# Attention outputs of a two-layer tower kept turned: sums spread by transfers, wide reciprocals, padded output weights

## The chip, the cores and the metric

The kernel runs on one core of one Trainium2 chip. Its time is the device time of one execution in microseconds (us). Single executions are also recorded by the hardware profiler; their times are what the rows below show.

## The reference

A token tower of two layers over 4 sequences of 1024 tokens with 192 features. Layer 0 is softmax attention with 12 heads of 16 features, then a mixture of 8 experts; layer 1 is a ReLU linear attention and a second mixture with a shared expert. The change touches the embedding, the attention of layer 0 and its close:

```python
h = take(weight.T, x, axis=0)                      # embedding, 4096 tokens x 192
xn = layernorm(h)
q, k, v = split(einsum('bnhd,hde->bnhe', heads(xn), W_qkv) + b_qkv)
scores = einsum('bihd,bjhd->bhij', q, k) / sqrt(192)
attn = einsum('bhij,bjhd->bihd', softmax(scores), v)
h = h + attn.reshape(b, n, 192) @ W_out + b_out
x2 = layernorm(h); route = softmax(x2 @ router_w + router_b)   # then the experts
```

## The kernel before

One program runs stage after stage; within a stage each engine (TensorE, VectorE, ScalarE, GpSimd, and SP for transfers) has its own list of instructions, and semaphores order them. A barrier stands between stages.

**embed_and_project** goes through 8 chunks of 512 tokens. GpSimd gathers rows of the table into `h`; VectorE normalises; TensorE turns the rows and multiplies them by the q, k and v weights. q and k are split into three bf16 parts: ScalarE makes the high part, VectorE the remainder (`remainder`), ScalarE the middle part, GpSimd subtracts for the low part (three subtractions for each chunk, L239). SP sends the parts of each chunk to DRAM (L257) and loads group 0's stacks back early.

**softmax_attention** handles 12 groups (4 sequences times 3 groups of 4 heads), each in 16 steps (two halves of 512 queries, 8 key tiles of 128). In a step TensorE computes scores for 4 heads into four PSUM banks, ScalarE exponentiates them (L661), and TensorE multiplies them by `v_ext` (L780): v padded to 32 columns per head, of which column 16 is 1, so row 32 s + 16 of the result holds the sum of head s. The row maxima that the exponent needs are computed a group ahead: 64 products per group go through a ring of three PSUM banks (`ring_full`, `ring_free`), and VectorE reduces each over 512 columns (`maximum`, L601). The order of ring units is written out by hand in `split_units` and `tail_units`: 4 maxima in each step, one group and six steps ahead, so that they run beside groups 0 to 9 whole and the first ten steps of group 10. The tail units use the same ring. Unit `rows` turns the row maxima in two halves; ScalarE negates them (L680), SP stores and reloads them into `q_rest`. Unit `out` handles a finished half of a group: ScalarE copies the accumulated outputs (`copy_out`, L666), TensorE turns them with four transposes (L766), ScalarE copies them to `turned` (L673), VectorE inverts the 16 sums of each token row (`invert`, L616: 4 tiles of tokens times 4 heads), GpSimd multiplies into `attn` (`divide`, L583). VectorE performs an inversion two steps of units after its place in the order.

Before the first group, row maxima of group 0 and of the first 6 steps of group 1 come another way: TensorE forms differences of two halves of the keys with negated keys `k_neg`, ScalarE takes their ReLU, VectorE joins and reduces (L623). ScalarE first negates the keys of groups 0 and 1 (L698), and waits for the loads of both. SP begins the stage with the loads of groups 1 and 2, 24 each. GpSimd clears `v_ext`, sets rows of ones, copies v, and makes constants for the router.

**close_attention** runs 8 chunks in a loop: GpSimd copies rows of `attn`, TensorE turns them, ScalarE copies them (`rows_ta`, `rows_tb`), TensorE multiplies by `wo_a` and `wo_b` (128 rows; 64 rows and one for the bias; L1012, L1013), VectorE adds to `h` (L932) and normalises into one of two buffers `x2`, which SP stores; TensorE turns `x2` and forms the router's logits. VectorE waits for the store of two chunks earlier before it writes `x2`. SP loads the expert weights at the start of this stage. `route` then builds one-hot tables in the space of `attn`.

Of the kernel before, what the change touches and what calls it, by code (L numbers as in the profile page):

```python
# [24 lines left out]
P = 128  # L25
# [156 lines left out]

def embed_and_project(nc, a, s):


    with ExitStack() as ctx:
        new_sem = s.semaphores

        def sb(name, shape, dt=F32):
# [22 lines left out]
               ("var", "std", "xn", "xt_ps", "xt", "v_ps", "high", "middle", "low")}  # L212
        two["sent"] = s.parts_sent
# [5 lines left out]
        def _(pool):  # L219
# [8 lines left out]
            for chunk in range(-GATHERED_AHEAD, NT // CT):  # L228
# [7 lines left out]
                for r in range(3 if chunk >= 0 else 0):  # L236
                    k, u = divmod(chunk, 2)
                    pool.wait_ge(two["middle"][u], START + 3 * k + r + 1)
                    nc.gpsimd.tensor_tensor(parts[:, u, r, 2, :], rest[:, u, r, :], parts[:, u, r, 1, :],  # L239
                                            ALU.subtract).then_inc(two["low"][u], 1)  # L240

        @block.sync
        def _(sp):
# [5 lines left out]
            for b in range(B):  # L249
                for u in range(2):  # L250
                    sp.wait_ge(two["low"][u], START + 3 * (b + 1))
                    cols = slice(u * CHUNK, (u + 1) * CHUNK)
                    for r, (src, which, row) in enumerate(((slice(0, P), 0, 0), (slice(0, P), 1, 0),
                                                           (slice(0, DB), 0, P), (slice(DB, P), 1, P))):
                        n = src.stop - src.start
                        dst = s.qk_parts[which, :, bass.ds(b * D + row, n), cols]
                        sp.dma_start(dst.rearrange("c r t -> r c t"),  # L257
                                     parts[src, u, min(r, 2), :, :]).then_inc(two["sent"][u], 16)
                    early = 2 * b + u - 3
                    if early == 0:  # L260
                        for w in range(2):
                            sp.wait_ge(two["sent"][w], START + 64)
                    if 0 <= early < 4:
                        load_stack(sp, s, 0, 0, early // 2, early % 2)

        @block.vector
        def _(dve):
# [20 lines left out]
            def remainder(c, r):  # L288
# [3 lines left out]
                dve.wait_ge(two["low"][u], START + 3 * k)  # L292
# [6 lines left out]
            for c in range(CHUNKS):  # L299
                following = norm(c + 2) if c + 2 < CHUNKS else None  # L300
                remainder(c, 0)
                remainder(c, 1)
                if following:
                    normalise(c + 2, *following)
                remainder(c, 2)

# [100 lines left out]
def softmax_attention(nc, a, s):  # L407
# [10 lines left out]
    with ExitStack() as ctx:  # L418
# [5 lines left out]
        ps, v_nat, attn = s.psum, s.v_nat, s.attn  # L424
# [5 lines left out]
        IT = HALF // P  # L430
# [6 lines left out]
        max_rows = sb("max_rows", [HD, NG, 2, P], BF16)  # L437
        inv = sb("inv", [P, 2, IT, GH])
        turned = sb("turned", [P, 2, HALF])
# [5 lines left out]
        def per_group(name):  # L445
# [7 lines left out]
        inv_done, out_done, v_init, ones_row, constants = (  # L453
            new_sem("sa_" + n) for n in ("inv_done", "out_done", "v_init", "ones_row", "constants"))
# [31 lines left out]
        def tail_units(n, st):  # L486

            tail = []
            if st == 1 and n > 0:
                tail.append(("out", n - 1, 1))  # L490
            if st == TB + 1:
                tail.append(("out", n, 0))
            if st == STEPS - AHEAD + 1 and n + 1 < GROUPS:
                tail += [("rows", n + 1, 0), ("rows", n + 1, 1)]
            if st == STEPS - 1 and n == GROUPS - 1:
                tail.append(("out", n, 1))
# [3 lines left out]
        order = [u for n, st in steps for u in split_units(n, st) + tail_units(n, st)]  # L500
# [11 lines left out]
        def load_max(sp, g, b):  # L512

            sp.dma_start(max_dram[g].rearrange("(u k) t -> k u t", u=2), max_rows[:, g, :, :]).then_inc(max_stored[g], 16)
# [7 lines left out]
        def _(sp):  # L522
            for g in range(1, NG):
                load_stacks(sp, s, 0, g)
            for dst, src in s.out_loads(a, 0):
                sp.dma_start(dst, src).then_inc(s.out_weights, 16)
            s.semaphores.make_ready(sp)
            sp.wait_ge(rows_taken, START + 2)
            load_max(sp, 0, 0)
            for n in range(GROUPS - 1):  # L530
                b, g = divmod(n, NG)
                for u in range(2):
                    sp.wait_ge(*taken(("rows", n + 1, u)))
                load_max(sp, (n + 1) % NG, (n + 1) // NG)
# [5 lines left out]

        @block.gpsimd
        def _(pool):
            s.semaphores.clear_past()
            nc.gpsimd.memset(v_ext[:], 0.0).then_inc(v_init, 1)
            pool.wait_ge(v_init, START + 1)
            nc.gpsimd.memset(v_ext[:, :, :, :, HD:HD + 1], 1.0).then_inc(v_init, 1)
# [31 lines left out]
            def divide(n, half):  # L578
                b, g = divmod(n, NG)
                pool.wait_ge(inv_done, START + 2 * n + half + 1)  # L580
                heads = turned[:, half, :].rearrange("p (i s w) -> p i s w", s=GH, w=W)
                dst = attn[:, b * TB + half * IT:b * TB + (half + 1) * IT, g * GD:(g + 1) * GD]
                nc.gpsimd.tensor_tensor(dst.rearrange("p i (s d) -> p i s d", s=GH), heads[:, :, :, 0:HD],  # L583
                                        inv[:, half].unsqueeze(3).to_broadcast([P, IT, GH, HD]), ALU.mult
                                        ).then_inc(out_done, 1)

            for n in range(NG):
                extend_v(n)
            router_constants()
            for n in range(GROUPS):  # L590
                for half in range(2):
                    divide(n, half)
                if n + NG < GROUPS:
                    extend_v(n + NG)

        @block.vector
        def _(dve):
# [14 lines left out]
            def invert(n, half):  # L612

                dve.wait_ge(*taken(("out", n, half)))
                heads = turned[:, half, :].rearrange("p (i s w) -> p i s w", s=GH, w=W)
                nc.vector.reciprocal(inv[:, half], heads[:, :, :, HD]).then_inc(inv_done, 1)  # L616
# [19 lines left out]
            combine_at = {min(newest[n] + SLOTS, place[("rows", n, 0)]): n for n in newest}  # L636
            invert_at = {place[u] + 2 * PER: u[1:] for u in order if u[0] == "out"}
            for i, unit in enumerate(order):
                if i in combine_at:
                    n = combine_at[i]  # L640
                    combine(n, [taken(order[j]) for j in range(newest[n] - SLOTS + 1, newest[n] + 1)
                                if order[j][0] == "max"])
                if unit[0] == "max":
                    maximum(unit, *turn(i))
                if i in invert_at:
                    invert(*invert_at[i])
            for i, out in invert_at.items():
                if i >= len(order):
                    invert(*out)

        @block.scalar
        def _(act):
# [11 lines left out]
            def copy_out(n, half):  # L664
                act.wait_ge(pv_done[n % NG], START + STEPS * (n // NG) + TB * (half + 1))
                nc.scalar.copy(out_t[:, half, :], ps[:, OUT, :]).then_inc(out_copied[half], 1)  # L666

            def take_turned(n, half, r, k):

                act.wait_ge(ring_full[r], START + k + 1)  # L670
                if n > 0:
                    act.wait_ge(out_done, START + 2 * n + half - 1)
                nc.scalar.copy(turned[:, half, :], ps[:, 4 + r, :]).then_inc(ring_free[r], 1)  # L673

            def take_rows(n, u, r, k):
# [4 lines left out]
                nc.scalar.activation(max_rows[:, n % NG, u, :], ps[0:HD, 4 + r, 0:P], ACT.Identity, scale=-1.0  # L680
# [2015 lines left out]
```

## Time and profile before

| | us |
|---|---|
| three timed runs | 1649.63, 1644.98, 1642.12 |
| median | 1644.98 |
| profiled execution: its time, its span | 1634.06, 1632.4 |
| TensorE busy over the span | 1446.0 (89%) |
| VectorE busy | 1004.4 (62%) |
| ScalarE busy | 745.6 (46%) |
| GpSimd busy | 380.1 (23%) |
| mean granted TensorE clock | 0.932 of full |

Times in the views are counted from the first instruction. A stretch's row gives, for each engine, the busy time and the instructions in it, then the granted clock of TensorE as a share of 2.4 GHz, the share of the DMA engines and the GB/s. In a timeline a row is one instruction or a run of equal ones, and the bracket behind it is how long its engine sat idle before it and what ended that. PE is TensorE, PEld its weight loads, DVE VectorE, ACT ScalarE, POOL GpSimd, SPq the queue of transfers.

The embedding ends at about 96 us, the differences at 142, the attention at 649, the close at 727; the rest of the span (routing, experts, layer 1) is not edited except for names, semaphores and one wait in `route`.

### The profile page before, as it was taken

Reading aid. Unit: us, or ns where it says so; the run is one execution under the profiler, and the core shown is the slowest. Engines: PE = TensorE matmul, PEld = TensorE weight load, DVE = VectorE, ACT = ScalarE, POOL = GpSimd, SP = SyncE. Lnnn points to the kernel's source line nnn. Section 1 sums busy time; section 2 is a strip of 40 time slices with the busy share of each in tenths; the row PEclk is TensorE's granted clock in tenths of the full one; section 3 lists DMA queues with packets and bytes.
Section 4 is the critical chain, followed back from the end, with each engine's and each line's share of the span. In section 5 each row is a group of like instructions: output and inputs, shape, how many; then the busy total and the mean of one; then the engine's idle time right before and its main releaser. Section 6 shows DMA issues by size and latency. Waiting matters only on the chain. (4 is left out here: it accounts for less than half of the span.)

```text
span 1632.4 us, 32648 instructions
## 1 busy us (share of the span) xinstructions
PE 1446.0 (89%) x11416; PEld 911.8 (56%) x11417; DVE 1004.4 (62%) x2356; ACT 745.6 (46%) x1148; POOL 380.1 (23%) x430
## 2 busy tenths in 40 slices
PE   5757999999999998875999957999988779999997
PEld 3421332332323322774999925677775459999984
DVE  6637999999999960465443365745534744444437
ACT  3546777777777787222333221221123323333331
POOL 6650000000000000102445350000000226666640
PEclk9878999999999999686999978999899879999999
DMA  2560111111111000811111130000001501111126
GB/s 85 170 182 2 40 40 40 39 38 32 37 33 37 28 1 31 231 49 54 41 46 46 39 97 5 11 11 11 20 11 63 131 13 58 58 58 58 57 70 208
DMA packets 67242, 93.16 MB, mean 57 GB/s; under 512 B 12245, under 2 KB 52376, under 8 KB 66120
## 3 DMA queue, kind: packets, MB, share of 16 engines
q1 hardware_dynamic: 54856, 66.67, 13.9%
q0 software_dynamic: 12288, 25.18, 5.3%
q8 instruction: 62, 1.02, 0.3%
q14 instruction: 36, 0.29, 0.1%
HBM read 61.82 MB, written 29.98 MB: 56 GB/s over the span
## 5 line engine op out<-in xcount | busy, mean ns | idle before, releaser
L601 DVE TENSOR_REDUCE sa_half_max<-psum 128x1 f32<-128x512 f32 x680 | 424.6, 683 | 30.8 <-PE psum L756 29.7
L661 ACT ACTIVATE sa_probs<-psum 128x1024 f32<-128x1024 f32 x384 | 372.1, 1021 | 71.3 <-PE psum L740 69.5
L780 PE MATMUL psum<-sa_probs,sa_v_ext 128*32 128x512 f32 x1536 | 205.4, 607 | 0.6 <-ACT sa_probs L661 0.6
L1738 PE MATMUL psum<-ex_xt,ex_w_a 128*128 128x128 f32 x1504 | 183.8, 280 | 0.0
L1608 DVE TENSOR_TENSOR ex_g<-ex_silu,psum 128x384 f32<-128x384 f32 (+1 forms) x112 | 67.1, 599 | 182.3 <-PE psum L1738 180.4
L1738 PEld LDWEIGHTS psum<-ex_xt,ex_w_a 128*128 128x128 f32 x1504 | 173.1, 193 | 6.9 <-issue 0.2
L756 PEld LDWEIGHTS psum<-k_main,q_main 64*128 64x128 bf16 x680 | 45.8, 93 | 190.8 <-DVE sa_half_max L601 142.3
L736 PE MATMUL psum<-q_main,k_main 64*128 64x512 bf16 x768 | 147.8, 382 | 4.7 <-DVE sa_half_max L623 2.2
L1481 POOL DMA_INDIRECT ex_x<-x_tokens,ex_tokens x112 | 109.8, 981 | 175.6 <-PE psum L1715 154.8
L740 PE MATMUL psum<-q_rest,k_rest 33*128 33x512 bf16 x768 | 147.5, 381 | 0.0
L1572 ACT ACTIVATE ex_silu<-psum 128x384 f32<-128x384 f32 (+1 forms) x112 | 59.3, 529 | 189.6 <-PE psum L1738 189.6
L756 PE MATMUL psum<-k_main,q_main 64*128 64x512 bf16 x680 | 142.6, 385 | 0.0
L1748 PE MATMUL psum<-w_e_down,ex_g 128*128 x752 | 140.7, 327 | 0.0
L583 POOL TENSOR_TENSOR attn<-sa_turned,sa_inv 128x256 f32<-128x256 f32 x24 | 14.9, 622 | 513.6 <-DVE sa_inv L616 513.6
L1494 POOL DMA_INDIRECT y_rows<-ex_y,ex_to_rows x112 | 116.3, 1038 | 43.0 <-issue 26.2
L1748 PEld LDWEIGHTS psum<-w_e_down,ex_g 128*128 128x128 f32 x752 | 119.7, 190 | 0.3 <-issue 0.2
L1729 PE MATMUL psum<-ex_xt,ex_w_b 64*128 64x128 f32 x1504 | 101.1, 283 | 1.3 <-ACT ex_xt L1566 1.3
L1729 PEld LDWEIGHTS psum<-ex_xt,ex_w_b 64*128 64x128 f32 x1504 | 90.2, 191 | 14.1 <-issue 11.9
L1624 DVE COPY ex_w_a<-w_e_up_a 128x768 f32 (+1 forms) x112 | 68.5, 612 | 28.3 <-issue 25.1
L1232 POOL TENSOR_TENSOR sh_work<-sh_work 128x512 f32<-128x512 f32 x6 | 11.1, 1852 | 309.8 <-ACT sh_work L1292 298.8
L1578 ACT COPY ex_w_b<-w_e_up_b 128x384 f32 (+1 forms) x112 | 61.6, 550 | 34.7 <-issue 29.5
L736 PEld LDWEIGHTS psum<-q_main,k_main 64*128 64x128 bf16 x768 | 37.8, 95 | 54.6 <-ACT sa_probs L661 24.8
(307 smaller groups left out, 2144.8 us busy)
## 6 DMA issues: line engine op xcount, KB each, us to landing
attn<-y_rows SPq DMA_DIRECT2D x24, 384.0 KB, 4.2
qk_parts<-qk_split SPq DMA_DIRECT2D x16, 384.0 KB, 3.2
q_main<-qk_parts SPq DMA_DIRECT2D x96, 64.0 KB, 2.2
k_main<-qk_parts SPq DMA_DIRECT2D x96, 64.0 KB, 2.2
x_tokens<-x SPq DMA_DIRECT2D x16, 384.0 KB, 2.6
qk_parts<-qk_split SPq DMA_DIRECT2D x16, 192.0 KB, 4.0
q_rest<-qk_parts SPq DMA_DIRECT2D x48, 64.0 KB, 2.2
k_rest<-qk_parts SPq DMA_DIRECT2D x48, 64.0 KB, 2.2
```

What stands on the lines that cost most here:

```text
L601: nc.vector.tensor_reduce(half_max[:, n % NG, hd, qt, half:half + 1], ps[:, 4 + r, :], AX.X, ALU.max).then_inc(ring_free[r], 1)
L661: nc.scalar.activation(probs[:, st % 2, 2 * pair:2 * pair + 2, :], ps[:, 2 * pair:2 * pair + 2, :], ACT.Exp, scale=SCALE0).then_inc(exp_do ...
L736: nc.tensor.matmul(ps[:, 2 * pair + odd, :], k_main[rows, g, pair, keys], q_main[rows, g, pair, queries], start=True, stop=False)
L740: last = nc.tensor.matmul(ps[:, 2 * pair + odd, :], k_rest[rows, g, pair, keys], q_rest[rows, g, pair, queries], start=False, stop=True)
L756: last = nc.tensor.matmul(ps[:, 4 + r, :], q_main[rows, g, hd // 2, qt * P:(qt + 1) * P], k_main[rows, g, hd // 2, half * 512:(half + 1) * ...
L780: last = nc.tensor.matmul(ps[hd * W:(hd + 1) * W, OUT, :], v_ext[:, g, kt, hd, :], probs[:, st % 2, hd, :], start=(kt == 0), stop=(kt == T ...
L1481: pool.indirect_dma_start(out=x[:, u, :], out_offset=None, in_=x_tokens, in_offset=bass.IndirectOffsetOnAxis(ap=tokens[:, 2 * buf + u:2 * ...
L1494: pool.indirect_dma_start(out=y_rows, out_offset=bass.IndirectOffsetOnAxis(ap=to_rows[:, u:u + 1], axis=0), in_=y[:, u, :], in_offset=None ...
L1624: nc.vector.tensor_copy(w_a[:, u], up_a[:, :, bass.ds(e, 1), :].rearrange("p w o f -> p w (o f)")).then_inc(w_a_done, 1)
L1729: last = nc.tensor.matmul(ps[:, bank + u, cols], w_b[rows_of, u, cols], xt[rows_of, u, v, :], start=(c == 0), stop=False, skip_group_check ...
L1738: last = nc.tensor.matmul(ps[:, bank + u, c * P:(c + 1) * P], w_a[:, u, v, c * P:(c + 1) * P], xt[:, u, v, :], start=False, stop=True, ski ...
L1748: last = nc.tensor.matmul(ps[:, PS_Y + u, 0:D], g[:, u, c * P:(c + 1) * P], w.down(u, c), start=(c == 0), stop=(c == FC - 1))
```

## The change

- **Outputs stay turned.** `v_ext` has ones in columns 16 to 31 of each head's 32, so the sum appears in 16 rows beneath each head's 16 outputs. The `out` ring units, their transposes, `turned` and `inv` go. SP copies, with four transfers for each half, the 16 rows of sums of each head beside its outputs (`spread_sums`); VectorE takes the reciprocal of all of `sums`, 128 x 512, in place; GpSimd multiplies `out_t` by it, 128 x 512, into `turned_rows`, which lies in `attn` for one half of a sequence and in `v_nat` for the other.
- **Padded output weights.** `wo_t` holds for each group of 4 heads the 16 rows of weights of each head at rows 32 s, zeros between. A tile of tokens takes three products instead of two. The bias is added to `h` by GpSimd during the attention.
- **Close.** No copy and turn of rows; the loop is written out; normed rows go into `attn` instead of a double buffer; projections run one chunk ahead in four banks.
- **Row maxima** are turned in one transpose of 32 columns instead of two of 16, and the unit stands ahead of the last two maxima of its step.
- **Start of attention.** ScalarE negates group 1's keys only before the sixteenth difference.
- **Embedding.** VectorE takes the third subtraction of each chunk, one chunk later (`last_low`); the last chunk's send moves into the attention, behind group 1's loads.

```diff
-                for r in range(3 if chunk >= 0 else 0):
+                for r in range(2 if chunk >= 0 else 0):          # GpSimd, embedding
...
+            def last_low(c):
+                k, u = divmod(c, 2)
+                dve.wait_ge(two["middle"][u], START + 3 * k + 3)
+                nc.vector.tensor_tensor(parts[:, u, 2, 2, :], rest[:, u, 2, :], parts[:, u, 2, 1, :],
+                                        ALU.subtract).then_inc(two["last_low"][u], 1)
...
                 remainder(c, 0)
+                if c:
+                    last_low(c - 1)
                 remainder(c, 1)
...
-            for g in range(1, NG):
-                load_stacks(sp, s, 0, g)
-            for dst, src in s.out_loads(a, 0):
+            load_stacks(sp, s, 0, 1)
+            send_parts(sp, s, B - 1, 1)
+            load_stacks(sp, s, 0, 2)
+            sp.wait_ge(wo_clear, START + 1)
+            for dst, src in s.turned_out_loads(a):
                 sp.dma_start(dst, src).then_inc(s.out_weights, 16)
+            sp.dma_start(bias[:], a["w0_out"][D:D + 1, :].partition_broadcast(P)).then_inc(bias_loaded, 16)
...
+            def spread_sums(n, half):
+                sp.wait_ge(out_copied[half], START + n + 1)
...
+                for hd in range(GH):
+                    first = hd * W
+                    sp.dma_start(sums[first:first + HD, half, :], out_t[first + HD:first + 2 * HD, half, :]
+                                 ).then_inc(sums_spread[half], 16)
...
+            for n in range(GROUPS):
+                if n:
+                    spread_sums(n - 1, 1)
+                    load_next(n - 1)
+                spread_sums(n, 0)
+                if n + 1 < GROUPS:
+                    sp.wait_ge(*taken(("rows", n + 1)))
+                    load_max(sp, (n + 1) % NG, (n + 1) // NG)
+            spread_sums(GROUPS - 1, 1)
...
-                nc.gpsimd.tensor_tensor(dst.rearrange("p i (s d) -> p i s d", s=GH), heads[:, :, :, 0:HD],
-                                        inv[:, half].unsqueeze(3).to_broadcast([P, IT, GH, HD]), ALU.mult
+                nc.gpsimd.tensor_tensor(s.turned_rows(2 * b + half)[:, g, :], out_t[:, half, :], sums[:, half, :], ALU.mult
                                         ).then_inc(out_done, 1)
...
-                nc.vector.reciprocal(inv[:, half], heads[:, :, :, HD]).then_inc(inv_done, 1)
+                dve.wait_ge(sums_spread[half], START + 4 * 16 * (n + 1))
+                nc.vector.reciprocal(sums[:, half, :], sums[:, half, :]).then_inc(inv_done, 1)
...
+            invert_after = {(n + 1, 4): (n, 1) for n in range(GROUPS)} | {(n, TB + 4): (n, 0) for n in range(GROUPS)}
...
-                for unit in split[2:] + tail_units(n, st):
+                for unit in tail_units(n, st) + split[2:]:
...
+            def project_out(c):                                   # TensorE, close
...
+                        for g in range(NG):
+                            last = nc.tensor.matmul(dst, rows_t[:, g, toks], wo_t[:, g, :], start=(g == 0),
+                                                    stop=(g == NG - 1))
...
+            project_out(0)
+            for c in range(CHUNKS):
+                if c + 1 < CHUNKS:
+                    project_out(c + 1)
+                transpose_x2(c)
+                compute_logits(c)
```

## Rows read from the trace of the kernel before

**Rows 1.** Stretches: length, busy us (instructions) of PE, PEld, DVE, ACT, POOL; clock; DMA.

```profile
220.00:270.00 50.00, 48.62 (x386) 14.73 (x386) 46.79 (x79) 39.37 (x46) 2.42 (x4) 1.00 0.12 33
...
600.00:650.00 50.00, 45.27 (x350) 9.49 (x346) 1.37 (x5) 43.47 (x50) 3.25 (x5) 1.00 0.02 4
```

**Rows 2.** VectorE's waits from 170 to 600: us in total, times, longest.

```profile
DVE sa_half_max L601 <- PE psum L756: 21.9, 30, 0.9
```

**Rows 3.** Groups by line and shape: count, busy us, mean ns, idle before.

```profile
L601 DVE TENSOR_REDUCE sa_half_max<-psum 128x1 f32<-128x512 f32 x680 | 424.6, 683 | 30.8 <-PE psum L756 29.7
...
L132 DVE RECIPROCAL ra_tmp<-ra_tmp 128x4 f32<-128x4 f32 x16 | 2.8, 178 | 0.5
...
L1338 DVE RECIPROCAL ro_total<-ro_total 128x32 f32<-128x32 f32 x2 | 0.7, 352 | 0.1
...
L239 POOL TENSOR_TENSOR qk_split<-ep_rest,qk_split 128x512 bf16<-128x512 f32 x24 | 27.5, 1161 | 21.3 <-ACT qk_split L337 21.1
```

**Rows 4.** Timeline of one group's middle: start, us, instruction, idle before.

```profile
302.69 0.69 DVE L601 TENSOR_REDUCE sa_half_max<-psum 128x1 f32<-128x512 f32 x1 [0.65 <-PE psum L756]
...
307.70 0.24 DVE L616 RECIPROCAL sa_inv<-sa_turned 128x16 f32<-128x16 f32 x1
...
308.73 1.07 PE L780 MATMUL psum<-sa_probs,sa_v_ext 128*32 128x512 f32 x8
308.84 3.80 DVE L601 TENSOR_REDUCE sa_half_max<-psum 128x1 f32<-128x512 f32 x6 [0.89 <-PE psum L756]
...
350.20 0.24 DVE L616 RECIPROCAL sa_inv<-sa_turned 128x16 f32<-128x16 f32 x1
```

**Rows 5.** Timeline of TensorE behind two waits of over 2 us.

```profile
141.68 0.61 PE L736 MATMUL psum<-q_main,k_main 64*128 64x512 bf16 x2 [2.18 <-DVE sa_half_max L623]
...
145.18 0.60 PE L736 MATMUL psum<-q_main,k_main 64*128 64x512 bf16 x2 [1.61 <-ACT sa_probs L661]
...
149.74 0.64 PE L736 MATMUL psum<-q_main,k_main 64*128 64x512 bf16 x2
...
1231.11 1.57 PE L1108 MATMUL psum<-sh_down,sh_work 128*128 128x192 f32 x8 [2.31 <-DVE sh_work L1128]
```

**Rows 6.** Stretches behind those two waits.

```profile
142.00:151.00 9.00, 7.39 (x34) 1.50 (x32) 2.30 (x4) 5.31 (x6) 0.00 (x0) 0.50 0.00 0
...
1231.00:1241.00 10.00, 8.03 (x40) 5.77 (x40) 6.11 (x24) 4.14 (x7) 0.00 (x0) 1.00 0.13 41
```

**Rows 7.** Timeline around the start of the attention, SP's queue and ScalarE.

```profile
93.20 2.73 SPq L257 DMA_DIRECT2D qk_parts<-qk_split  x4
...
102.20 1.82 SPq L170 DMA_DIRECT2D k_main<-qk_parts  x4
...
109.55 1.15 ACT L698 ACTIVATE sa_k_neg<-k_main 128x512 bf16<-128x512 bf16 x2 [11.72 <-DMA k_rest<-qk_parts]
...
120.31 0.40 SPq L526 DMA_DIRECT2D wr_b<-w_router  x1
```

**Rows 8.** Transfers by tile: count, KB each, median us to landing.

```profile
q_main<-qk_parts SPq DMA_DIRECT2D x96, 64.0 KB, 2.2
```

**Rows 9.** Timeline of the attention's end and the closing stage.

```profile
646.18 0.59 ACT L666 COPY sa_out_t<-psum 128x512 f32<-128x512 f32 x1 [1.19 <-PE psum L780]
...
648.52 0.62 POOL L583 TENSOR_TENSOR attn<-sa_turned,sa_inv 128x256 f32<-128x256 f32 x1 [12.80 <-DVE sa_inv L616]
...
685.40 0.18 DVE L128 RECIPROCAL ca_tmp<-ca_std 128x4 f32<-128x4 f32 x1 [6.33 <-DMA x_tokens<-x]
...
708.14 1.06 DVE L932 TENSOR_TENSOR h<-h,psum 128x384 f32 x2
...
713.35 0.49 PE L1012 MATMUL psum<-wo_a,ca_rows_ta 128*128 128x192 f32 x2
713.68 0.49 PE L1013 MATMUL psum<-wo_b,ca_rows_tb 65*128 65x192 f32 x2
...
714.47 1.01 DVE L932 TENSOR_TENSOR h<-h,psum 128x384 f32<-128x384 f32 x2
```

More of the change, by code:

```diff
@@ L249, in _ @@
             for b in range(B):
[L250 to L258, printed above, removed]
+                for u in range(2 if b + 1 < B else 1):
+                    send_parts(sp, s, b, u)
                     early = 2 * b + u - 3
@@ L635, in _ @@
             newest = {n: max(i for i, u in enumerate(order) if u[:2] == ("max", n)) for n in range(1, GROUPS)}
[L636 to L649, printed above, removed]
+            combine_at = {min(newest[n] + SLOTS, place[("rows", n)]): n for n in newest}
+            invert_after = {(n + 1, 4): (n, 1) for n in range(GROUPS)} | {(n, TB + 4): (n, 0) for n in range(GROUPS)}
+            for at in steps:
+                for unit in units(*at):
+                    i = place[unit]
+                    if i in combine_at:
+                        n = combine_at[i]
+                        combine(n, [taken(order[j]) for j in range(newest[n] - SLOTS + 1, newest[n] + 1)
+                                    if order[j][0] == "max"])
+                    if unit[0] == "max":
+                        maximum(unit, *turn(i))
+                if at in invert_after:
+                    invert(*invert_after[at])
+            invert(GROUPS - 1, 1)
         @block.scalar
@@ L882, in _ @@
             tokens = s.x_tokens[0].rearrange("(t p) d -> p t d", p=P)
-            with sp.Fori(0, B) as k:
-                for u in range(2):
-                    sp.wait_ge(two["x2"][u], START + k + 1)
-                    sp.dma_start(tokens[:, tiles_of((u, k)), :], x2[:, u]).then_inc(s.x_saved[u], 16)
-        def before(sem, u, k):
-            return (sem[1], START + k) if u == 0 else (sem[0], START + k + 1)
+            for c in range(CHUNKS):
+                sp.wait_ge(x2_done, START + c + 1)
+                sp.dma_start(tokens[:, tiles_of(c), :], attn[:, tiles_of(c), :]).then_inc(s.x_saved[c % 2], 16)
@@ L892, in _ @@
         @block.gpsimd
         def _(pool):
-            def take(u, k):
-                pool.wait_ge(two["rows_ps"][u], START + k)
-                pool.nop(nofuse=True)
-                nc.gpsimd.tensor_copy(rows[:, u], attn[:, tiles_of((u, k)), :]).then_inc(two["rows"][u], 1)
-                pool.wait_ge(two["rows"][u], START + k + 1)
-            def step(this, prev, nxt):
-                if nxt:
-                    take(*nxt)
-            take(0, 0)
             s.semaphores.clear_past()
-            pipeline(pool, B, lambda: None, step, lambda: None)
```

334 lines of the change are left out of this document (164 added, 170 removed).

## The prediction

> **What bounds the kernel now.** The change lies in the first 728 of 1632 us: embedding, softmax attention of layer 0, and the stage that closes it. I read the busy time by stretches first [rows 1]: in the attention's steady part VectorE is busy 46.8 of 50 us at a granted clock of 1.00, and in its last stretch (600 to 650) VectorE is nearly free and ScalarE is busy 43.5 of 50. TensorE shows 97% there, but a busy TensorE in this profile is not one at its peak, so I looked at who waits for whom [rows 2]: VectorE waits 30 times for TensorE's maxima in 430 us, 21.9 us in all. That is two times per output and once per row maxima: ten groups times two outputs plus ten times one. Everything else on VectorE is back to back: 64 reductions of 512 columns per group at 0.624 us (424.6 us busy over 680) [rows 3] are 39.9 of the 42.50 us between the same inversion of two groups [rows 4]. So VectorE sets the pace of ten of the twelve groups (those beside which maxima of a later group still run), and what is added to it there is paid in full.
>
> **The change, part by part.** All times are against the profiled execution, 1634.06 us with a span of 1632.4; the median of the three timed runs, 1644.98, is 10.9 above it, and I carry the difference over unchanged.
>
> *Inversions on VectorE.* Before, an output is turned first, so a reciprocal covers 16 sums per partition. Now it stays turned, the sums are spread over 16 partitions by transfers, and the reciprocal covers 512 columns. Reciprocals in the trace cost 178 ns for 4 elements and 352 for 32 [rows 3], and 0.24 us for the 16 now [rows 4]: (352 - 178) / 28 = 6.2 ns for each further element, a straight line. For 512: 178 + 508 x 6.2 = 3.33 us; I take 3.35. The nearest wide VectorE row is the 512-column reduction at 683 ns [rows 3]; that is the lower bound, and it would need the line to break. Twenty inversions stand between maxima ((n, step 12) for n = 0 to 9 and (n + 1, step 4) for n = 0 to 9): 20 x (3.35 - 0.25) = +62.0 us (bound below: 20 x 0.44 = +9).
> The Trainium skill ("VectorE: DVE Perf Modes", on the hardware budget of the 8-slice pipeline) says that a reciprocal is an iterative division with a repeat count of 8. Eight cycles at the page's 0.96 GHz would be 8.3 ns for each element, so 4.4 us by estimate and 21 us more in the sum; the rows show 6.2 ns, and I go by them.
>
> *Waits that go.* The 20 output turns (four transposes, a ring slot held until ScalarE has copied it) leave TensorE's order. Each costs VectorE a wait like the 0.65 us in [rows 4]: -13.0 us. The row maxima take one slot instead of two; the 0.89 us there become about 0.45, ten times: -4.5 us. With the reciprocals ahead of it VectorE finds its three slots full, so I put no other wait in their place. ScalarE loses 24 copies and 11 small ones; it is covered by VectorE except in the last stretch, where two copies are gone: -1 us.
>
> *TensorE stands still.* While VectorE inverts, the slots stay full. TensorE still has one group of products with v to do (1.07 us [rows 4]) and a maximum, then waits until the reciprocal and one reduction are past: 3.35 + 0.62 - 1.2 = about 2.75 us. A wait of 2.18 us before 141.68 was followed by a clock of 0.50 until about 151, 1.2 in place of 2.4 GHz; one of 2.31 before 1231.11 left it at 1.00 [rows 5, 6]. So half to three quarters of 20 waits should lower it; I take 12. At the half clock a step lasts 149.74 - 145.18 = 4.56 us against 4 x 0.624 = 2.50, so TensorE then sets the pace and each us at the low clock loses 1 - 2.50 / 4.56 = 0.45. In the row the low stretch lasted 10 us, but with another wait of 1.61 in it; here work is queued, and I take half, 5 us. 12 x 5 x 0.45 = +27 us (bounds: 0, and 20 x 10 x 0.45 = +90).
> The Trainium skill ("TensorE: Matmul & The Clock Gate", on psum-queue depth-cycling) says that short idle times between groups of matmuls, from cycling through PSUM slots, can swing the clock between its two levels. By it the term lies nearer its upper bound; the rows are divided.
>
> *Queues.* Spreading adds four transfers per output on SP. Four loads issue in 1.82 us [rows 7] and land in 2.2 [rows 8], so sums are spread 4.0 us after the copy, some 10 us (four steps) before VectorE asks. Behind them on SP stand the 24 loads of the next batch (about 11 us, no later than step 7) and the row maxima; neither is late. GpSimd's product grows from 256 to 512 columns, 0.62 to about 1.16 us by its 128x512 row [rows 3], with 20 us between. Clearing the padded weights and adding the bias to h are some 15 us on GpSimd before its first product is due. All at nothing; if the sums came late, VectorE would wait in order, ahead of all maxima.
>
> *Start of attention.* ScalarE now negates only group 0's keys first, and group 1's before difference 15. Before, it stood 11.72 us waiting for group 1's loads [rows 7] and VectorE's joins behind it. These loads are issued in 11 us, well before the fifteenth pair (1.3 us each). The two negations (1.15 us) now stand amid the differences. SP, done at 120.7 before [rows 7], gets a 2.7 us send and two loads more and is free near 125, as the row maxima's store is wanted at about 122; they still land before the last join. -11.7 + 1.15 = about -11 (bounds -12, -7).
>
> *Embedding.* GpSimd gives one of three subtractions per chunk (1.16 us) to VectorE (some 0.7 us, like a 512-wide reduction), which does it one chunk later, so each send leaves 1 to 3 us later; the last send (2.73 us [rows 7]) leaves the stage's end. Gathers come earlier, sends later: -1 (bounds -4, +4).
>
> *End of attention and the closing stage.* From the last output copy to the end of its division were 648.52 + 0.62 - 646.18 = 2.96 us [rows 9]. Now: copy 0.6, spread 4.0, reciprocal 3.35, product 1.16, hand-overs 0.3 = 9.4, nothing beside it: +6.5. Then the closing stage needs no copy of rows, no transposes and no copies of them, and the 6.33 us wait for a store [rows 9] goes, since normed rows stay in attn. But each tile takes three products with padded weights for two: 12 pieces of 0.33 us per chunk (713.35 to 713.68) for 8. The pace before was 714.47 - 708.14 = 6.33 us per chunk; TensorE, busy throughout, gets 1.3 us more on the loop logits, projection, addition, transposes, so 6.3 to 7.6; I take 7.4. The start: two chunks of projection, the first at the low clock (7.8 + 3.9), then one turn and the first norm, about 22 us to the third addition; five further turns make 59 to the last one, where before 714.47 + 1.01 - 649.14 = 66.3 passed. -7. Together about 0 (bounds -7, +8).
>
> Sum: 62 - 13 - 4.5 - 1 + 27 - 11 - 1 + 0 = **+58.5**: 1692.6 on the profiled execution, **1703** on the median.
>
> **Rivals.**
> *The clock holds.* Everything as above without +27: +31, 1676. For it: the wait before 1231.11. Against it: 20 tries of 2.75 us, longer than both waits in the rows.
> *The clock falls nearly each time and stays low.* 18 x 10 x 0.45 = 81 in place of 27: +113, 1758. For it: the 9 us row at 0.50. Against it: full queues behind the wait, where that row had a second gap.
> *The reciprocal does not grow with width.* At the pace of the other 512-wide work, 0.69 us, 20 of them add 8.8, TensorE never stands still, and the end is 2.7 shorter: 8.8 - 17.5 - 1 - 11 - 1 - 2.7 = -24, 1621, faster than before. It turns the sign below about 1.8 us a reciprocal (20 x 1.8 = 4.9 + 17.5 + 13). Against it: three widths on one line.
> *Sums come late.* If SP is held, by loads of the next batch, past step 12, VectorE stands in front of all maxima; each us late, 20 times, is +20 on top. SP's 5 us of margin speak against it.
>
> **How the numbers follow.** Forecast 0.50, clock holds 0.27, clock low throughout 0.10, narrow cost 0.08, late sums 0.05. Between the first two the number of falls moves smoothly; with the bounds of start and end the range from 1660 to 1745 holds about 8 in 10. A measurement of this kernel tells 0.5% (8 us) from no change: slower 0.88, within 0.04, faster 0.08.
>
> **What would show it.** Right: the reciprocals at 3.3 us, 24 of them; VectorE's waits for TensorE in the steady part fewer than 30, unless the clock is low; inversions of two groups 46 to 50 us apart instead of 42.5; dips of the granted clock behind the reciprocals; ScalarE's 11.7 us wait gone; additions of the closing stage 7 us apart. Wrong: a reciprocal under 1.8 us, a pace of groups under 44 us, or a closing stage shorter by more than 15 us.

## The result, and the profile after

The changed kernel takes 1709.45 us (median of 4 runs, 1705.26 to 1711.22), the kernel before 1643.55 on the same chip (4 runs, 1635.91 to 1649.63): a ratio of 1.040 with a 95% interval of 1.0351 to 1.0448. The forecast was 1703 within 1660 to 1745. The profiled execution has a span of 1707.3 us at a mean granted clock of 0.906, where before had 1632.4 at 0.932.

First the page's groups of the changed kernel (line, engine, operation, output<-input, count, busy us, mean ns, idle before). The reciprocal covers 128x512 now and takes 3343 ns; the reduction beside it is as it was in [rows 3].

```profile
L654 DVE TENSOR_REDUCE sa_half_max<-psum 128x1 f32<-128x512 f32 x680 | 423.2, 681 | 50.0 <-PE psum L806 49.0
...
L668 DVE RECIPROCAL sa_sums<-sa_sums 128x512 f32<-128x512 f32 x24 | 80.2, 3343 | 38.6 <-DMA sa_sums<-sa_out_t 38.6
```

The changed kernel in a short stretch behind one inversion, in the stretch of [rows 1], and over the attention from 150 us to its last row maxima (length; busy us of PE, PEld, DVE, ACT, POOL; clock; DMA):

```profile
218.00:222.00 4.00, 3.98 (x19) 0.92 (x19) 3.04 (x5) 1.94 (x2) 0.76 (x1) 0.50 0.00 0
...
220.00:270.00 50.00, 44.59 (x319) 12.33 (x318) 45.58 (x67) 31.85 (x35) 3.08 (x3) 0.91 0.15 38
...
150.00:660.00 510.00, 455.98 (x3262) 128.04 (x3258) 467.65 (x680) 327.47 (x355) 30.25 (x29) 0.91 0.14 35
```

VectorE, 46.8 of 50 us busy before, is still the busiest, but the clock of the stretch 220 to 270 fell from 1.00 to 0.91. The timeline of that inversion (start, us, instruction, idle before it) shows how:

```profile
214.07 3.34 DVE L668 RECIPROCAL sa_sums<-sa_sums 128x512 f32<-128x512 f32 x1
214.93 0.09 PEld L806 LDWEIGHTS psum<-k_main,q_main 64*128 64x128 bf16 x1 [0.84 <-DVE sa_half_max L654]
214.93 0.39 PE L806 MATMUL psum<-k_main,q_main 64*128 64x512 bf16 x1
217.33 2.41 DVE L654 TENSOR_REDUCE sa_half_max<-psum 128x1 f32<-128x512 f32 x4
...
218.02 0.61 PE L806 MATMUL psum<-k_main,q_main 64*128 64x512 bf16 x1 [2.70 <-DVE sa_half_max L654]
...
220.40 1.29 DVE L654 TENSOR_REDUCE sa_half_max<-psum 128x1 f32<-128x512 f32 x2 [0.66 <-PE psum L806]
...
223.20 1.29 DVE L654 TENSOR_REDUCE sa_half_max<-psum 128x1 f32<-128x512 f32 x2 [1.50 <-PE psum L806]
```

Read it down: VectorE inverts for 3.34 us; TensorE fills the ring's last slot at 214.93, then waits 2.70 us; when it may go on its clock is at 0.50 (1.2 in place of 2.4 GHz), and now VectorE, back at its maxima, waits for TensorE, 0.66 and 1.50 us at a time. Two microseconds behind each of the twenty inversions of the steady part look the same (first, second and last of the twenty; the clock is 0.50 to 0.74 in every one):

```profile
167.75:169.75 2.00, 2.00 (x11) 0.59 (x7) 1.47 (x3) 0.76 (x1) 0.55 (x1) 0.50 0.00 0
193.44:195.44 2.00, 2.00 (x15) 0.57 (x15) 2.00 (x5) 1.40 (x2) 1.04 (x2) 0.65 0.03 8
...
647.14:649.14 2.00, 2.00 (x15) 0.57 (x15) 2.00 (x5) 1.40 (x2) 0.49 (x1) 0.72 0.01 4
```

So VectorE's waits [rows 2] grew, though the outputs' turns that caused most of them are gone (150 to 660 us: us in total, times, longest):

```profile
DVE sa_half_max L654 <- PE psum L806: 41.4, 60, 1.5
```

Where the 74.9 us between the two spans lie, by four marks: the first and the last group's row maxima, the end of the last division, the first instruction of the routing. Before (the division's end is in [rows 9]):

```profile
132.60 0.19 DVE L609 TENSOR_TENSOR sa_row_max<-sa_half_max 128x32 f32<-128x32 f32 x1
...
599.68 0.19 DVE L609 TENSOR_TENSOR sa_row_max<-sa_half_max 128x32 f32<-128x32 f32 x1
...
727.76 0.42 DVE L1333 TENSOR_REDUCE ro_top<-logits 128x32 f32<-128x256 f32 x1 [0.40 <-PEq L842]
```

After:

```profile
113.84 0.19 DVE L662 TENSOR_TENSOR sa_row_max<-sa_half_max 128x32 f32<-128x32 f32 x1
...
660.15 0.20 DVE L662 TENSOR_TENSOR sa_row_max<-sa_half_max 128x32 f32<-128x32 f32 x1
...
712.36 1.26 POOL L626 TENSOR_TENSOR v_nat<-sa_out_t,sa_sums 128x512 f32<-128x512 f32 x1 [13.66 <-DVE sa_sums L668]
...
795.26 0.42 DVE L1322 TENSOR_REDUCE ro_top<-logits 128x32 f32<-128x256 f32 x1 [0.39 <-PEq L883]
```

| stretch | before | after | difference | forecast |
|---|---|---|---|---|
| start to first row maxima | 132.6 | 113.8 | -18.8 | -12 |
| first to last row maxima | 467.1 | 546.3 | +79.2 | +71.5 (62 - 17.5 + 27) |
| to the end of the last division | 49.5 | 53.5 | +4.0 | +5.5 |
| closing stage | 78.6 | 81.6 | +3.0 | -7 |
| later stages | 904.6 | 912.0 | +7.4 | 0 |

The later stages are the same code. They took 911.4 us in e8 below (span 1731.3, routing from 819.91), which has all stages behind the attention as before has them, so I put the 7.4 down to that one profiled execution of before and not to the change; the medians differ by 65.9. The forecast column adds up to 58; the recorded 58.5 takes the last +6.5 and -7 together as 0.

### The profile page after: what moved, and what is told of

It is laid out like the page before. It is cut to its first block and busy times, and to the rows that moved or that the text cites. A ratio compares the mean times of both kernels' runs of the same rounds, so it can differ in the third digit from the quotient of the medians.

```text
span 1707.3 us, 32227 instructions
## 1 busy us (share of the span) xinstructions
PE 1482.2 (87%) x11308; PEld 917.6 (54%) x11309; DVE 1081.0 (63%) x2363; ACT 720.1 (42%) x1096; POOL 392.4 (23%) x420
## 5 line engine op out<-in xcount | busy, mean ns | idle before, releaser
L823 PE MATMUL psum<-sa_probs,sa_v_ext 128*32 128x512 f32 x1536 | 221.1, 650 | 0.6 <-ACT sa_probs L713 0.6
L806 PE MATMUL psum<-k_main,q_main 64*128 64x512 bf16 x680 | 172.1, 410 | 54.0 <-DVE sa_half_max L654 54.0
L806 PEld LDWEIGHTS psum<-k_main,q_main 64*128 64x128 bf16 x680 | 51.6, 96 | 263.0 <-DVE sa_half_max L654 187.3
L786 PE MATMUL psum<-q_main,k_main 64*128 64x512 bf16 x768 | 170.8, 409 | 4.6 <-DMA q_rest<-max_rows_dram 2.1
L790 PE MATMUL psum<-q_rest,k_rest 33*128 33x512 bf16 x768 | 170.9, 407 | 0.0
L668 DVE RECIPROCAL sa_sums<-sa_sums 128x512 f32<-128x512 f32 x24 | 80.2, 3343 | 38.6 <-DMA sa_sums<-sa_out_t 38.6
L626 POOL TENSOR_TENSOR attn<-sa_out_t,sa_sums 128x512 f32<-128x512 f32 x12 | 15.2, 1267 | 275.7 <-DVE sa_sums L668 275.7
L626 POOL TENSOR_TENSOR v_nat<-sa_out_t,sa_sums 128x512 f32<-128x512 f32 x12 | 15.2, 1264 | 268.7 <-DVE sa_sums L668 268.7
```

The lines of the kernel that those rows point to most:

```text
L668: nc.vector.reciprocal(sums[:, half, :], sums[:, half, :]).then_inc(inv_done, 1)
L786: nc.tensor.matmul(ps[:, 2 * pair + odd, :], k_main[rows, g, pair, keys], q_main[rows, g, pair, queries], start=True, stop=False)
L790: last = nc.tensor.matmul(ps[:, 2 * pair + odd, :], k_rest[rows, g, pair, keys], q_rest[rows, g, pair, queries], start=False, stop=True)
L806: last = nc.tensor.matmul(ps[:, 4 + r, :], q_main[rows, g, hd // 2, qt * P:(qt + 1) * P], k_main[rows, g, hd // 2, half * 512:(half + 1) * ...
L823: last = nc.tensor.matmul(ps[hd * W:(hd + 1) * W, OUT, :], v_ext[:, g, kt, hd, :], probs[:, st % 2, hd, :], start=(kt == 0), stop=(kt == T ...
```

## The experiments

The theory: the loss is the wide reciprocal on VectorE, once as VectorE's work (62 us) and once through TensorE, which stands still behind it and gets the lower clock (some 35 to 40 us). Rivals: the falls of the clock cost little; they come from the new order of the maxima; the loss lies in the transfers or the closing stage. Steady part means first to last row maxima, as in the table. Times are medians. Before was timed again beside each set of runs and took 1638.02 us beside e1 to e4, 1642.73 beside e5 to e8 and 1644.38 beside e9 to e11, so a few us between runs of different sets show nothing; the steady parts are compared too.

**e1, quarters.** One reciprocal becomes four, behind four successive steps:

```
-                nc.vector.reciprocal(sums[:, half, :], sums[:, half, :]).then_inc(inv_done, 1)
+                cols = slice(part * HALF // PIECES, (part + 1) * HALF // PIECES)
+                nc.vector.reciprocal(sums[:, half, cols], sums[:, half, cols]).then_inc(inv_done, 1)
...
+            invert_after = {(n + 1, 3 + p): (n, 1, p) ...} | {(n, TB + 3 + p): (n, 0, p) ...}
```

> The changed kernel with each reciprocal cut into four of 128 columns, one behind each of four successive steps, so that no wait of TensorE is longer than one piece. VectorE's work grows: by the two widths measured (178 ns at 4 elements, 3343 at 512: 6.2 ns each) a piece is 0.95 us, four are 3.8 against 3.34, 20 x 0.45 = +9. Theory (the 512-column reciprocal costs twice: 62 us of VectorE's time, and some 35 us because TensorE stands still behind it and its clock falls each time): the clock holds, 1709 - 35 + 9 = 1683, granted clock of 220 to 270 us near 1.00 in place of 0.91. Rival A (the falls cost little, VectorE's work is all): 1718. Rival B (any full ring lowers the clock, however short the wait): falls four times as many, 1720 or more.

1662.32 us (ratio to before 1.0145, 1.0106 to 1.0184): 47 less than the whole reciprocal, with more VectorE work. The steady part is 499.5 us, also 47 less. Stretch 220 to 270 of e1, then the quarters' group and VectorE's waits from 170 to 560:

```profile
220.00:270.00 50.00, 47.77 (x360) 13.81 (x356) 49.76 (x81) 35.34 (x39) 3.65 (x4) 1.00 0.17 43
```

```profile
L671 DVE RECIPROCAL sa_sums<-sa_sums 128x128 f32<-128x128 f32 x96 | 88.8, 935 | 38.5 <-DMA sa_sums<-sa_out_t 38.5
```

```profile
DVE sa_half_max L654 <- PE psum L811: 1.8, 8, 0.2
```

The clock is at 1.00 and VectorE busy 49.76 of 50 us. Both rivals named there fall. It came out 20 lower than expected: the clock term was larger than the 35 I had put, and a quarter costs less in the pace than its 0.95 us.

**e9, halves.** The same with `PIECES = 2`: VectorE's work is as in the change, only cut once.

> The changed kernel with each reciprocal in two pieces of 256 columns behind two successive steps (about 1.74 us each by 6.2 ns an element). TensorE would stand still about 1.1 us behind each, between the 2.7 us of the whole reciprocal and the 0.3 us of a quarter. VectorE's own work stays as changed within 3 us. Theory (the length of the wait decides whether the clock falls, and 1.1 us is below it): the clock holds as with quarters, 41 us less, 1668. Rival A (it falls behind each wait as long as the ring is full for a microsecond): forty falls, 1709 to 1730. Between: falls behind some of them, 1680 to 1700.

1666.12 us (ratio 1.0115, 1.0085 to 1.0145). Timeline of one half in e9, the stretch 220 to 270, and TensorE's waits for VectorE's maxima from 150 us to the last row maxima (total, times, longest); the last line is the same view of the whole reciprocal:

```profile
229.52 1.74 DVE L671 RECIPROCAL sa_sums<-sa_sums 128x256 f32<-128x256 f32 x1
```

```profile
220.00:270.00 50.00, 45.78 (x359) 13.41 (x352) 49.76 (x77) 35.10 (x39) 3.08 (x3) 1.00 0.17 45
```

```profile
PE psum L811 <- DVE sa_half_max L654: 42.2, 40, 1.1
```

```profile
PE psum L806 <- DVE sa_half_max L654: 54.0, 20, 2.7
```

This is the cleanest of the experiments. For each of the 20 outputs TensorE stands still 2.1 us in place of 2.7, but in two pieces of 1.1, and the clock stays at 1.00 in every 50 us from 150 to 600. Two reciprocals of 1.74 are 3.48 us against 3.34, and the steady part is 501.2 us in place of 546.3. So 45 us hang on whether the reciprocal comes in one piece. Whether it is the length of the single wait that counts, or the 0.6 us less in all, e9 does not separate; e8 below says more.

**e2, sixteen columns.** `reciprocal(sums[:, half, 0:16], sums[:, half, 0:16])`, the rest as changed. The kernel leaves out the other 496 reciprocals of each row, so its output is not the reference's.

> The changed kernel with the reciprocal over the first 16 of 512 columns only, the other columns are multiplied by the sums themselves (that part of the computation is changed); transfers, product and closing stage as they are. Theory (reciprocal and the clock behind it are the whole loss): 20 x 3.1 = 62 and 35 us of clock go in the steady part and 2 x 3.1 at the end: 1709 - 103 = about 1606, below the kernel before (1643); groups 40.7 us apart. Rival A (the clock falls for another reason, as the order of the maxima): 1709 - 68 = 1641. Rival C (the loss lies in the transfers or the closing stage): 1690 or more.

1603.80 us (ratio 0.9795, 0.9758 to 0.9832), steady part 443.8 us. VectorE's waits from 150 to 640:

```profile
DVE sa_half_max L654 <- PE psum L806: 4.0, 20, 0.2
```

The reciprocal is the whole loss, and more: without it the change is a gain. This run splits the steady part. Against the changed kernel it is 102.6 us shorter; 20 x (3.34 - 0.25) = 62 of it is VectorE's work, 41 is left for the clock (45 by e9). Against before, which inverts as many columns, it is 23.3 shorter: the worth of the turns and slots that left TensorE's ring.

**e3, gathered sums.** The whole division is kept, and the reciprocal is narrow. One row of sums per head goes to 32 partitions of 16 columns, is inverted there, and is spread from a scratch in memory:

```
+                    sp.dma_start(few[hd * 32:(hd + 1) * 32, half, :],
+                                 out_t[row:row + 1, half, :].rearrange("o (q c) -> o q c", q=32)
+                                 ).then_inc(sums_few[half], 16)
...
+                nc.vector.reciprocal(few[:, half, :], few[:, half, :]).then_inc(inv_done, 1)
...
+                sp.dma_start(few_dram[half].rearrange("s (q c) -> (s q) c", q=32), few[:, half, :]
...
+                    sp.dma_start(sums[first:first + HD, half, :], few_dram[half, hd:hd + 1, :].partition_broadcast(HD)
```

> The changed kernel with the whole division kept but narrow: four transfers gather one row of sums per head into 128x16, VectorE inverts 16 columns (0.25 us), one store and four loads spread the reciprocals over 16 partitions each. Theory: as with 16 columns, 1606, plus some 4 us at the end, where gather, store and load follow each other with nothing beside them (4.5 + 0.25 + 7 against 4 + 3.35): 1610. Rival D (the longer queue on SP makes sums or the row maxima late): VectorE waits at its reciprocal ahead of all maxima, each us 20 times, 1630 or more.

1606.29 us (ratio 0.9811, 0.9769 to 0.9852): 103 below the changed kernel and 32 below before. The reciprocals' group, and VectorE's only kind of wait from 170 to 540:

```profile
L687 DVE RECIPROCAL sa_few<-sa_few 128x16 f32<-128x16 f32 x24 | 5.9, 244 | 47.7 <-DMA sa_few<-sa_out_t 47.7
```

```profile
DVE sa_half_max L673 <- PE psum L825: 3.6, 18, 0.2
```

None of these waits is for a transfer. The second hop adds a transfer time where nobody is waiting; the 47.7 us idle lie in the last stretch, where VectorE has nothing else to do.

**e4, GpSimd inverts.** `nc.gpsimd.tensor_tensor(sums, sums, minus_one, ALU.pow)` ahead of the product, no reciprocal on VectorE.

> The changed kernel with the reciprocal taken off VectorE: GpSimd raises the spread sums to the power -1 (128x512) ahead of its product. No run has shown what that operation costs there. Theory: if it is below some 15 us it hides behind the maxima and VectorE has neither reciprocals nor waits: 1709 - 67 - 35 = 1607, plus at the end what it takes beyond 3.35 us, twice. Rival E: it takes more than 20 us, then GpSimd sets the pace of the groups at two of them each, 12 x 2 x its time: at 30 us some 1950.

3146.76 us (2 runs). The page's group of e4:

```profile
L624 POOL TENSOR_TENSOR sa_sums<-sa_sums,sa_minus_one 128x512 f32<-128x512 f32 x24 | 1966.0, 81918 | 19.1 <-DMA sa_sums<-sa_out_t 19.1
```

81.9 us each: rival E, far beyond its example of 30. GpSimd's 1966 us set the pace.

**e8, the reciprocal alone.** The kernel before with `nc.vector.reciprocal(spare[:, half, :], turned[:, half, :])` ahead of each narrow one.

> The kernel before, with one 128x512 reciprocal of the turned output into a tile that nobody reads, ahead of each narrow one; nothing else of the change. Theory (the reciprocal alone brings both losses): 20 x 3.3 = 66 in the steady part, some 40 of clock behind it, 4 more at the end: 1640 + 108 = about 1748, group pace 42.5 + 10.5 = 53 us. Rival (the falls of the clock come from the new order, without turned outputs in TensorE's ring): the clock holds in most groups, 1640 + 70 = 1710.

1733.55 us against 1642.73 (ratio 1.051, 1.043 to 1.059). Stretch 220 to 270 of e8, and VectorE's waits from 150 us to its last row maxima:

```profile
220.00:270.00 50.00, 44.77 (x322) 12.95 (x320) 44.91 (x67) 31.98 (x37) 1.79 (x3) 0.90 0.12 33
```

```profile
DVE sa_half_max L602 <- PE psum L758: 44.7, 55, 1.5
```

The clock falls in the old order too, so the rival that blames the new order is out. But the sum missed: 91 us in place of 108, and the steady part grew by 85.8 (552.9 us) in place of 106. Of this 20 x 3.34 = 67 is VectorE's work. VectorE's waits are 44.7 us (last row maxima at 683.24) against 23.7 in before from 150 to 600, so the clock cost about 21 and not 40.

The trace shows one difference. TensorE's 20 waits behind the reciprocals have two lengths here, by turns: ten of 2.81 us and ten of 1.65 (1.64 to 1.65). One of the first and two of the second kind, then two microseconds behind each:

```profile
204.56 0.61 PE L758 MATMUL psum<-k_main,q_main 64*128 64x512 bf16 x1 [2.81 <-DVE sa_half_max L602]
...
283.19 0.39 PE L758 MATMUL psum<-k_main,q_main 64*128 64x512 bf16 x1 [1.65 <-DVE sa_half_max L602]
...
333.89 0.39 PE L758 MATMUL psum<-k_main,q_main 64*128 64x512 bf16 x1 [1.65 <-DVE sa_half_max L602]
```

```profile
204.81:206.81 2.00, 2.00 (x11) 0.59 (x7) 1.48 (x3) 0.75 (x1) 0.40 (x1) 0.50 0.00 0
...
283.44:285.44 2.00, 2.00 (x19) 0.53 (x15) 2.00 (x5) 1.39 (x2) 0.00 (x0) 1.00 0.00 0
334.14:336.14 2.00, 2.00 (x11) 0.55 (x7) 1.56 (x4) 0.97 (x2) 0.00 (x0) 0.50 0.00 0
```

Behind all ten waits of 2.81 the clock is at 0.50; behind the ten of 1.65 it held at 1.00 five times and fell to 0.50 or 0.51 five times, with the same instructions ahead of the two shown. So there were 15 falls and not 20. Read in pieces of half a microsecond, the time at the half clock from 150 us to the last row maxima is 85 us here and 96 in the change, so the fewer falls are worth about 11 x 0.45 = 5 of the 20 us by which the clock cost less than expected. Part of before's waits may lie where the clock's loss now lies; that was not tested, and the rest stays open. At 1.65 the length of the wait does not decide alone; what else does, no run here shows. A wait of 1.65 in one piece lowered the clock in half the cases, where e9's 2.1 in two pieces never did. One of the four runs took 1708.93 us at a mean clock of 0.921 against 0.904 to 0.905 in the others; that run has no timeline, so why is open.

**e5, e6, e10, the start.** Three single undoings in the changed kernel: both groups' keys negated first (e5), the third subtraction back on GpSimd (e6), the last send back in the embedding stage (e10):

```
 e5:             negate(0)
+                negate(1)
...
 e6: -                for r in range(2 if chunk >= 0 else 0):
+                     for r in range(3 if chunk >= 0 else 0):
...
 e10: -                for u in range(2 if b + 1 < B else 1):
+                      for u in range(2):
```

> The changed kernel with the second group's keys negated first again, ahead of all differences, as before the change; all else as changed. Theory (the start gains 11 us by this one move): ScalarE waits for the second group's loads, some 10 to 11 us more before the first difference; 1709 + 10.5 = 1720, first row maximum combined at about 124 us in place of 113.8. Rival (the start gains by the earlier end of the embedding stage alone): unchanged, 1709.

> The changed kernel with the third subtraction of each chunk of the embedding given back to GpSimd; the late send of the last chunk stays in the attention. Theory (GpSimd's queue set the pace of the embedding: gathers came late behind its subtractions): the stage ends some 6 us later, first row maximum combined at about 120 in place of 113.8, 1715. Rival (the send moved past the stage's end made the gain): at most 1 us, 1709.

> The changed kernel with the last chunk's send put back into the embedding stage, ahead of its end; the third subtraction stays with VectorE. Theory (the start gained 18.8 us: 10.6 by the late negation, 3.0 by the third subtraction, so about 5 by this move): first row maximum combined at 118 to 119 us in place of 113.8, 1714. Rival (the parts don't add, as the send waits for work that ends anyway): at most 1 us, 1709.

The first row maxima of e5, e6 and e10 in turn, to compare with 113.84:

```profile
124.39 2.59 DVE L662 TENSOR_TENSOR sa_row_max<-sa_half_max 128x32 f32<-128x32 f32 x1
```

```profile
116.85 0.19 DVE L653 TENSOR_TENSOR sa_row_max<-sa_half_max 128x32 f32<-128x32 f32 x1
```

```profile
116.60 0.19 DVE L661 TENSOR_TENSOR sa_row_max<-sa_half_max 128x32 f32<-128x32 f32 x1
```

10.6, 3.0 and 2.8 us later. The times are 1719.92, 1715.14 and 1710.11. e5 is as expected (its instruction lasts 2.59 us here, but the last row maxima, at 670.78 against 660.15, are also 10.6 later). At this mark e6 and e10 show about half of what was expected. In total e6 is where it was forecast, 5.7 above the change, while e10 is only 0.7 above it, as its rival has it, so its 2.8 rests on the mark alone. Executions of the same start differ: the changed start gives 113.83 to 115.03 in the change, e1, e2, e3, e7, e9 and e11, the old one 130.30 in e8 against 132.60 in before. So the 2.4 of the 18.8 us that belong to none of the three are no more than two executions of the old start differ by.

**e7, the closing stage filled.** Only TensorE's order:

```
             project_out(0)
+            project_out(1)
             for c in range(CHUNKS):
-                if c + 1 < CHUNKS:
-                    project_out(c + 1)
                 transpose_x2(c)
+                if c + 2 < CHUNKS:
+                    project_out(c + 2)
                 compute_logits(c)
```

> The changed kernel with one order changed in the closing stage: TensorE projects chunk c + 2 between the turn of chunk c and its logits, where it projected chunk c + 1 ahead of the turn. The work is the same. Theory (the 8.4 us a chunk come from TensorE's wait of 0.82 us between turn and logits and the clock that falls behind it): TensorE runs through at 12 x 0.33 + 0.9 + 1.8 = 6.6 us a chunk, additions 6.6 to 6.9 apart, granted clock 1.00 there, 8 x 1.6 = -13: 1696. Rival (the third product with padded weights sets the pace, or VectorE's norm): additions stay over 8 us apart, 1709.

1693.38 us (ratio 1.0305, 1.0284 to 1.0327). First the changed kernel around one chunk: an addition, TensorE's wait between turn and logits, and the addition two chunks later; then a stretch of its closing stage:

```profile
754.42 0.54 DVE L951 TENSOR_TENSOR h<-h,psum 128x384 f32<-128x384 f32 x1
...
757.86 0.36 PE L1019 MATMUL psum<-wr_a,ca_x_t 128*128 128x8 f32 x2 [0.82 <-ACT ca_x_t L972]
...
771.34 0.54 DVE L951 TENSOR_TENSOR h<-h,psum 128x384 f32<-128x384 f32 x1
```

```profile
745.00:772.00 27.00, 24.53 (x155) 23.75 (x154) 17.31 (x69) 2.37 (x6) 0.00 (x0) 0.90 0.34 126
```

Then the same two views of e7:

```profile
741.44 1.01 DVE L951 TENSOR_TENSOR h<-h,psum 128x384 f32<-128x384 f32 x2
...
747.95 1.01 DVE L951 TENSOR_TENSOR h<-h,psum 128x384 f32<-128x384 f32 x2
```

```profile
741.00:768.00 27.00, 27.00 (x202) 27.00 (x202) 22.22 (x91) 3.16 (x8) 0.00 (x0) 1.00 0.53 196
```

Two chunks take 16.92 us in the change (8.46 each) and one 6.51 here; TensorE is busy 27.00 of 27 us at full clock, with the same products. The stage is 14.9 us shorter (routing starts at 780.38 in place of 795.26).

**e11, both.** e3 with e7's order.

> The changed kernel with narrow reciprocals by gathering transfers and with chunk c + 2 projected between the turn and the logits of chunk c in the closing stage. Theory (the two losses are separate): 1606 - 15 = 1591, 3% below the kernel before, steady pace of the maxima 40.4 us a group, additions of the closing stage 6.5 apart. Rival (the later stages take the closing stage's gain back, as their loads land late): 1606.

1590.78 us (5 runs; ratio to before 0.9684, 0.9659 to 0.9709). The gains of 103 and 15 add up; this version beats both kernels.

## Why the prediction was right, term by term

The forecast's direction and mechanism held: VectorE sets the pace, the reciprocal is paid in full, and TensorE loses its clock behind it. The total was 6 us low on the medians, and in part that is luck: several terms missed in opposite directions. On the profiled executions it was 16 low (58.5 against 74.9), and 7.4 of that are the later stages of before's execution. Of the signs named, 24 reciprocals of 3.34 us and the dips behind them came. The inversions of two groups are 50.5 us apart, just past the 46 to 50 named; the additions of the closing stage are 8.5 apart and not 7; and ScalarE's wait of 11.72 us is not gone but 5.40.

- *Inversions, +62.* Measured 20 x (3.34 - 0.25) = 62. The straight line through 4 and 32 elements in [rows 3] held to 512 (3.35 forecast, 3.343 measured) and at the two widths between (0.935 at 128, 1.74 at 256). The Trainium skill ("VectorE: DVE Perf Modes", on the hardware budget of the 8-slice pipeline) gives the reciprocal a repeat count of 8; read as eight cycles an element that was 4.4 us by my estimate, and the measured 3.343 decides against the estimate.
- *Waits that go, -17.5.* Measured 23.3 (e2 against before). 18.3 of them are the waits themselves: over the steady part VectorE waits 29.7 us for TensorE's maxima in before (33 times) and 11.4 in e2 (23 times). The rest I can't place by a view.
- *TensorE stands still, +27.* The mis-sized term: 41 (e2) to 45 (e9). The 0.91 from 150 to 660 us is about 510 x 0.09 x 2 = 92 us at the half clock, 4.6 for each of 20 inversions on average (96 us and 4.8 in pieces of half a microsecond), where I took 5; 0.45 lost per us I also keep, as 20 x 4.6 x 0.45 = 41. What was wrong is the count: I took 12 falls of 20, and there were 20. Two waits of before, one followed by the low clock and one not [rows 5, 6], were too few to put a rate on.
  The Trainium skill ("TensorE: Matmul & The Clock Gate", on psum-queue depth-cycling) pointed in this direction: short idle times from cycling through PSUM banks can swing the clock between its levels. The trace agrees for waits of 2.70 us, 20 times in 20, and bounds the rule here: with the same ring, waits of 1.1 us left the clock at 1.00 (e9, 40 waits), and waits of 1.65 did both (e8). It holds for this stage only: the closing stage, below, lost its clock behind 0.82 us.
- *Queues, nothing.* Right: in the steady part VectorE never waits for the spread sums, and GpSimd's product takes 1.27 us (1.16 estimated) with over 20 idle. "Sums come late" is out.
- *Start of attention, -11.* Right: 10.6 by the late negation (e5).
- *Embedding, -1.* Wrong: about -8 against before's execution and about -6 against e8's, which has before's embedding; either is outside the bounds of -4 to +4. I called the gathers earlier and the sends later a draw; the third subtraction off GpSimd gave 3.0, and the send moved past the stage's end 2.8 (e6, e10). ScalarE's last copy of the stage shows it, in before and in the change (in e8 it starts at 88.24):

```profile
91.34 0.48 ACT L343 COPY v_nat<-psum 128x384 f32<-128x384 f32 x1 [0.20 <-PE psum L403]
```

```profile
83.59 0.48 ACT L363 COPY v_nat<-psum 128x384 f32<-128x384 f32 x1
```

- *End of attention, +6.5 - 1.* About right: +4.0. From the last copy to the end of the last division it is 713.62 - 704.53 = 9.1 us (9.4 forecast).
- *Closing stage, -7.* Wrong in sign: +3.0. I took 7.4 us a chunk with TensorE "busy throughout"; it is 8.5. The turned rows of the next chunk, which the change removes, had stood between a chunk's turn and its logits. Without them TensorE waits 0.82 us there, and the clock of the stage is 0.90. That is the lesson of the main term again, in a place where I looked only at the amount of work; e7 shows that order alone costs the 15 us.

Of the rivals, "the clock falls nearly each time and stays low" was right in its first half and wrong in its second.

## What to carry to other kernels

Before widening an operation on the engine that sets the pace, multiply its cost per element by the new width, and look for a narrow detour (here a gather over transfers that were free). Ask what each feeding engine does during the longest single instruction: cutting one 3.3 us instruction into two of 1.7 behind successive steps gave back 45 us, at nearly the same work. And when an edit removes work of TensorE, check which wait that work had been filling.

## What was not expected of the hardware

In the attention TensorE's clock answered to how its standing still was cut up: 20 waits of 2.7 us lowered it each time, 40 of 1.1 never did (e9), and of ten of 1.65 in e8 five did and five did not. So between 1.1 and 2.7 no length found here tells the outcome for sure. Nor is it a rule for other stages: in the closing stage three waits of 0.82 us in 27 went with a clock of 0.90, and without them it was 1.00 (e7). What differs between the two I did not try. And GpSimd's power costs 81.9 us over 128x512, where its product of the same size takes 1.27.
